# A four-layer conditional residual kernel: one root moved ahead of gathers, two products in banks of their own, and three pieces of VectorE work in other steps

### Which function is being tuned?

```python
x = x + L0(x, cond)   # per token: 16 heads x 32 dims, softmax over the heads, modulated linear before and after
x = x + L1(x, cond)   # low rank (30): U = cond @ W_dec + b_dec; out = x @ (U @ V) + bias
x = x + L2(x, cond)   # modulated linear, demodulated, clipped at +-256
x = x + L3(x, ...)    # below

def L3(x, ...):
    h = ln(ln(x) * pw_g[path] + pw_b[path]) * cp_g[comp] + cp_b[comp]
    t = ln(x) * tm_g[comp] + tm_b[comp];  s = ln(x) * ms_g[scale] + ms_b[scale]
    m, n, r = (x + mlp_ln(state_i) for the 3 states)     # one row for each batch
    cat = concat(w0*h, w1*t, w2*m, w3*n, w4*r, w5*s)     # w = softmax(aw)
    return ln(silu(cat @ W1 + b1) @ W2 + b2) * g + be
```

### Which lines change?

- GpSimd makes the root of the first output norm (tile 0) in step 1 ahead of the next tile's gathers and no longer behind them.
- The last tile's output projection goes to the bank `tp[2]`, the fourth chunk's layer-2 product to `tp[1]`. The first SiLU result lies in `x3s[3]`.
- VectorE makes the low part of W_out in tile 1 and no longer in tile 0.
- The sum that gives U's rows moves from behind step 22 into step 23.
- The MLP rows are multiplied by their gain one step earlier and get their offset one step earlier; the splits of W_o that lay between them go later.
- The mask of the last attention tile comes from a matmul and no longer from a ScalarE copy, and ScalarE makes the high part of the first group (`lift`) inside step T+1 and no longer ahead of it.

```diff
@@ order @@
-    if engine == "ACT":
-        yield "lift", 0
     yield "attend", T + 1
@@ helpers @@
+        def seeded(t):
+            return SEED_AT <= t < T - 1
+        def g_rows(d):
+            return x3s[3][:, :] if d == 0 else g_out[:, :]
+        def o_bank(n):
+            return ps_o[:, :] if n < T - 1 else tp[2][:, :, :].rearrange("p c q -> p (c q)")
+        def y_bank(n):
+            return tp[1][:, :, :].rearrange("p c q -> p (c q)") if n == C - 1 else ps_y[:, :]
@@ PE project_o @@
-                if later(n, 1):
+                if n == T - 1:
+                    pe.wait_ge(mix_step, nth(MIX, "back", T))
+                elif later(n, 1):
                     pe.wait_ge(x1_ready, n)
@@ PE attend @@
-                    if t >= SEED_AT:
+                    if seeded(t):
                         pe.wait_ge(mask_ready, 2 + t - SEED_AT + 1)
...
-                if has(1) and s - 1 < SEED_AT:
+                if has(1) and not seeded(s - 1):
@@ PE chunk @@
-                if later(n, 1):
+                if n == C - 1:
+                    pe.wait_ge(v_ready, T)
+                elif later(n, 1):
                     pe.wait_ge(y_ready, n)
@@ PE refine, turn of tt @@
-                        pe.wait_ge(v_ready, T)
+                        pe.wait_ge(y_ready, C)
                     turn(tt, tp[1]).then_inc(turned["t"], 1)
@@ ACT attend @@
-                    if SEED_AT <= t + 1 < T:
+                    if seeded(t + 1):
...
+                if s == T + 1:
+                    lift(0)
@@ DVE attend @@
+                if s == 23:
+                    dve.wait_ge(u_back, 16 * B)
+                    nc.vector.tensor_tensor(u_t[:, :], u_got[0:B * LOW, :], tab_part[0:B * LOW, :], ALU.add).then_inc(u_step, 1)
@@ DVE between(s) @@
                 if s == 3:
...
-                if s == 4:
                     dve.wait_ge(mlp_step, 12)
                     nc.vector.tensor_tensor(mlp_h2[m, :], mlp_h2[m, :], vec_g[m, :], ALU.mult).then_inc(mlp_step, 1)
-                if s == 5:
+                if s == 4:
                     dve.wait_ge(mlp_step, 13)
                     nc.vector.tensor_tensor(mlp_h2[m, :], mlp_h2[m, :], vec_be[m, :], ALU.add).then_inc(mlp_step, 1)
-                split_low(1, s - 3)
+                for c in {3: (), 4: (0,), 5: (1,), 6: (2, 3)}[s]:
+                    split_low(1, c)
@@ DVE refine @@
+                if c == 1:
+                    split("out")
-                if ahead and k >= 1:
+                elif ahead and k >= 1:
...
+                if c == 1:
+                    layer1_end(g, k - 1)
+                    layer2_end(g, k - 1)
                 if c == 0:
...
-                    split("out")
@@ POOL refine @@
+                if s == 1:
+                    power(LN3, d)
                 if has(-2):
...
-                if has(1) and d < T - 1:
+                if has(1) and 0 < d < T - 1:
                     power(LN3, d)
```

More of the change, by code:

```diff
@@ L615, in product_turned @@
             for n, (x, w_, c) in enumerate(terms):
-                mm = nc.tensor.matmul(out_ps[:, :], w_[:, c, at_], x[:, c], start=n == 0, stop=n == len(terms) - 1)
+                mm = nc.tensor.matmul(out_ps, w_[:, c, at_], x[:, c], start=n == 0, stop=n == len(terms) - 1)
             return mm
@@ L662, in project_o @@
                     pe.wait_ge(table_ready, 6)
-                product_turned(ps_o, slice(fo * P, (fo + 1) * P), (wo_hi, wo_lo), oh[g % 2], ol[g % 2]).then_inc(o_done, 1)
+                product_turned(o_bank(n), slice(fo * P, (fo + 1) * P), (wo_hi, wo_lo), oh[g % 2], ol[g % 2]).then_inc(o_done, 1)
             def column_sum():
@@ L928, in chunk @@
                 else:
-                    product_turned(ps_y, cols, Wt["2"], fh, fl).then_inc(l2_done, 1)
+                    product_turned(y_bank(n), cols, Wt["2"], fh, fl).then_inc(l2_done, 1)
             def low_rank(g):
@@ L968, in turn_g @@
                 else:
-                    pe.wait_ge(mix_step, nth(MIX, "back", T))
-                turn(g_out, tp[2]).then_inc(turned["g"], 1)
+                    pe.wait_ge(x1_ready, T)
+                turn(g_rows(d), tp[2]).then_inc(turned["g"], 1)
             def last_out():
@@ L1225, in layer2_out @@
                     act.wait_ge(const_ready, 4)
-                nc.scalar.activation(y[:, :], ps_y[:, :], ACT.Identity, bias=bias2[:, fo, b:b + 1],
+                nc.scalar.activation(y[:, :], y_bank(n), ACT.Identity, bias=bias2[:, fo, b:b + 1],
                                      scale=scale2[:, fo, b:b + 1]).then_inc(y_ready, 1)
@@ L1256, in silu @@
                 else:
+                    for p in range(3):
+                        act.wait_ge(x1_stored[p], 16 * len(range(p, T, 3)))
+                if d == 1:
                     act.wait_ge(w_lo_ready, 5)
-                nc.scalar.activation(g_out[:, :], ps_3[:, :], ACT.Silu).then_inc(g_ready, 1)
+                nc.scalar.activation(g_rows(d), ps_3[:, :], ACT.Silu).then_inc(g_ready, 1)
             def x3_high(b):
@@ L1382, in x1_end @@
                     dve.wait_ge(demod_ready, 3)
-                nc.vector.scalar_tensor_tensor(xb[n % 3][:, :], ps_o[:, :], demod_t[:, 1, fo, b:b + 1], xb[n % 3][:, :],
+                nc.vector.scalar_tensor_tensor(xb[n % 3][:, :], o_bank(n), demod_t[:, 1, fo, b:b + 1], xb[n % 3][:, :],
                                                ALU.mult, ALU.add).then_inc(x1_ready, 1)
@@ L1581, in prepare @@
                     nc.vector.scalar_tensor_tensor(flat(raw[0]), flat(raw[1]), wv[:, 3:4], flat(raw[0]), ALU.mult, ALU.add).then_inc(x_sum_ready, 1)
-                if s == 22:
-                    dve.wait_ge(u_back, 16 * B)
-                    nc.vector.tensor_tensor(u_t[:, :], u_got[0:B * LOW, :], tab_part[0:B * LOW, :], ALU.add).then_inc(u_step, 1)
                 if s == 22:
@@ L1704, in first_norm @@
                     low("t", b - 1, tp[1])
+                if b == 3:
+                    dve.wait_ge(turned["g"], 1)
                 if later(b, 4):
```

### What did one profiled run look like?

How to read it: one execution, slowest core, us unless ns; L and a number is a source line. 1 busy time by engine, 2 the same in 40 slices (tenths; PEclk the granted TensorE clock), 3 DMA queues, 4 the chain that set the end, 5 groups by cost and what they waited for, 6 DMA issues and landing times.

```text
span 999.5 us, 18149 instructions
## 1 busy us (share of the span) xinstructions
PE 972.3 (97%) x6540; PEld 775.5 (78%) x6540; DVE 664.3 (66%) x1215; ACT 501.4 (50%) x792; POOL 693.6 (69%) x634
## 2 busy tenths in 40 slices
PE   8989999999999899999999999999999999999995
PEld 5667777777787677888888888888888888888884
DVE  6688767688878778666665658566567556664542
ACT  2888878787887544343342443334234324323332
POOL 5656667575775449787777777778768768777861
PEclk8999999999999999999999999999999999999998
DMA  9644664464422562343133243332332233122220
GB/s 291 223 144 126 218 225 150 161 218 139 152 90 81 185 213 87 109 121 119 66 109 106 93 130 100 118 110 66 101 116 90 80 101 126 67 91 108 79 76 23
DMA packets 58558, 125.11 MB, mean 125 GB/s; under 512 B 8052, under 2 KB 12534, under 8 KB 57445
## 3 DMA queue, kind: packets, MB, share of 16 engines
q1 hardware_dynamic: 46116, 80.95, 24.2%
q0 software_dynamic: 11776, 41.95, 13.4%
q10 hardware_dynamic: 576, 1.05, 0.3%
HBM read 105.98 MB, written 17.95 MB: 124 GB/s over the span
## 4 chain that ended last, share of the span: by engine, by line
PE 70%; POOL 9%; issue 8%; DVE 5%; DMA 3%; ACT 3%; SPq 1%; POOLq 0%; DVEq 0%; ACTq 0%
PE ps L609 34%; PE ps_k L676 7%; PE ps_y L616 6%; PE ps_o L616 5%; PE tp L621 4%; PE ps_v L650 2%; PE ps_s L693 2%; DMA xb<-in_x_wide 1%; PE ps_u L725 1%; PE ps_z L940 1%; POOL h L1909 1%; PE tp L952 1%; DMA id_rows<-in_id_rows 1%; PE ps_vt L686 1%; PE ps_t L738 1%
## 5 line engine op out<-in xcount | busy, mean ns | idle before, releaser
L1895 POOL TENSOR_TENSOR rstd<-var_eps,half 128x1 f32<-128x1 f32 x95 | 53.6, 565 | 101.5 <-DVE var_eps L1649 100.7
L1258 ACT ACTIVATE g_out<-ps 128x512 f32<-128x512 f32 x32 | 19.1, 597 | 167.2 <-PE ps L1057 167.2
L1839 POOL TENSOR_TENSOR om<-om,bc 128x512 f32<-128x512 f32 x32 | 41.4, 1292 | 65.1 <-DVE om L1403 65.0
L1076 ACT ACTIVATE at_diag<-at 32x512 f32<-32x512 f32 x128 | 80.3, 628 | 9.2 <-DVE at L1435 7.6
L1655 DVE TENSOR_SCALAR shift_n<-mean_var,rstd 128x1 f32<-128x1 f32 x96 | 20.5, 214 | 96.6 <-POOL rstd L1895 94.2
L1076 ACT ACTIVATE k_diag<-kt 32x512 f32<-32x512 f32 x128 | 80.2, 626 | 1.1
L1826 POOL TENSOR_SCALAR xb<-xb,bias_o 128x512 f32<-128x512 f32 x32 | 52.9, 1653 | 39.9 <-DMA xb<-in_x_wide 39.8
L1212 ACT ACTIVATE h<-h,shift_n,rstd 128x512 f32<-128x512 f32 x32 | 26.1, 816 | 84.7 <-DVE shift_n L1655 84.7
L1635 DVE TENSOR_TENSOR t_lo<-tp,t_hi 128x512 fp32r<-128x512 f32 x64 | 43.8, 684 | 29.8 <-ACT t_hi L1208 29.8
L676 PE MATMUL ps_k<-wk_hi,xh 128*128 128x512 f32 x128 | 54.1, 426 | 0.5 <-DVE xl L1451 0.5
L1955 POOL DMA_INDIRECT path_rows<-in_path,pid x32 | 39.5, 1235 | 19.5 <-POOL pid L1943 19.5
(11 more groups left out here) (317 smaller groups left out, 3193.9 us busy)
## 6 DMA issues: line engine op xcount, KB each, us to landing
raw<-in_dec_w SPq DMA_DIRECT2D x30, 512.0 KB, 5.8
x_in<-in_x_turned SPq DMA_DIRECT2D x32, 256.0 KB, 5.0
xb<-in_x_wide SPq DMA_DIRECT2D x32, 256.0 KB, 3.9
x_dram<-xb SPq DMA_DIRECT2D x32, 256.0 KB, 3.5
xt<-x_dram SPq DMA_DIRECT2D x8, 1024.0 KB, 8.3
out<-o SPq DMA_DIRECT2D x31, 256.0 KB, 2.0
raw<-in_int_W SPq DMA_DIRECT2D x7, 1024.0 KB, 6.9
id_rows<-in_id_rows SPq DMA_DIRECT2D x32, 64.0 KB
```

The costliest lines, as they stand in the source:

```text
L1076: last = nc.scalar.activation(dst[g, :, q, :], src[g, :, :], ACT.Copy)
L1839: nc.gpsimd.tensor_tensor(om[:, :], om[:, :], bc[:, STYLE_O, t // TB, :], ALU.mult).then_inc(mix_step, 1)
L1895: nc.gpsimd.tensor_tensor(rstd[:, k:k + 1], var_eps[:, k:k + 1], half[:, :], ALU.pow).then_inc(norm_step[k], 1)
```

### What were the times without the change?

| what | before |
|---|---|
| median of three runs | 998.87 us |
| the profiled execution: its time, its span | 1001.27 us, 999.5 us |
| PE busy | 972.3 us (97%) |
| DVE, ACT, POOL busy | 664.3 us (66%), 501.4 us (50%), 693.6 us (69%) |
| mean granted clock of TensorE | 0.991 |
| chain that ended last, by engine | PE 70%, POOL 9%, issue 8%, DVE 5%, DMA 3%, ACT 3% |
| a 512-column matmul of the key product, mean | 394 ns and 426 ns (by line and tiles) |
| VectorE, 72.0 to 76.5 us | busy 4.29 of 4.50 us; PE busy 2.49, clock 0.95 |
| TensorE, 76.5 to 80.0 us | busy 3.50 of 3.50 us, clock 0.58 |
| TensorE, 500 to 900 us | busy 400.00 of 400.00 us, clock 1.00 |

### What happened to the run time?

About level: a run takes 0.35% less time than it did.

The kernel after takes 995.12 us (median of 20 runs, 992.66 to 998.39) against 998.86 us before (20 runs): a ratio of 0.9965, with a 95% interval of 0.9955 to 0.9974, so 3.5 us less by the ratio, between 2.6 and 4.5 (the two medians differ by 3.7). The profiled execution took 994.29 us, its span is 992.5 us. That is 7.0 us under the traced one of before, twice that; where the other half comes from is part of what follows.

What follows compares the result with a forecast made beforehand. TensorE was taken to bound the kernel, leaving only its early waits and the clock lost behind them; -3.3 + 0.7 - 1.1 - 1.2 + 0.4 - 0.5 = -5.0 us, a fifth taken off, gave 994.9 us, between 991.5 and 998.8.

Steps and rivals of the forecast that it cites:

- That TensorE bounds the kernel and only its waits can be won: TensorE busy 972 of 999.5 us, never stopping from 500 to 900; only its few waits in the first 400 us are winnable.
- The MLP rows, 3.3 us won and 0.7 given back: At 74 us: 2.0 wait, 0.9 slow scores, 0.4 around them go; 0.7 us lost to VectorE's load in steps 4 to 7.
- The two banks, 1.1 us: End of first part: TensorE's waits for y (0.6 us) and the last output projection's bank (0.5) go, 1.1 us.
- Half of 2.5 us from lift, mask, W_out and root, less 0.4 for the mask matmul: End of first part: about half the waits for at_diag (1.6 us) and tt (0.9) goes, 1.2 us; one added matmul costs 0.4.
- U's sum, 0.5 us: U's sum moved off the chain to ol may save 0.5 of TensorE's 0.7 us.
- A fifth taken off, as removed waits are found again a step later: Whole gain of 5.0 us cut by a fifth, as VectorE or GpSimd is as late as before a step later.
- the forecast's way to a slower kernel: Splits and W_out part land on busy VectorE: two new TensorE waits over 1 us, clock falls behind each; 1001 us.

### Why the forecast of 994.9 us held, and which of its terms did not

The kernel after takes 995.12 us where 994.9 was forecast. **The cause of the gain** is that TensorE waits less at three places of the first 400 us. Laid side by side at full clock, the traces give 0.5 us at the MLP rows (10.48 to 10.00 us for the step), 0.6 us at U's sum (10.4 to 9.8 us) and 1.5 us at the passage between the two parts (128.8 to 127.3 us from the 30th attention output to the fifth tile of the second part): 2.6 us in all, against 3.5 measured (2.6 to 4.5). The passage's part is that of the two banks, the lift and the mask: with only W_out's low part put back it is 1.4 us. With the MLP and U parts alone the kernel took 997.55 us, with all but the MLP part 996.10. The steady second part is where it was: 513.1 and 513.2 us from the fifth tile to the last in two traces of before, 513.3 after.

- **That TensorE bounds the kernel and only its waits can be won: held.** No busy stretch got shorter but by the clock.
- **The MLP rows, 3.3 us won and 0.7 given back, as VectorE had the same work and a longer first step: mis-sized on both sides, and what was given back had another cause.** The wait of 2.0 us did go, but a wait of 1.57 us for `at_diag` stands behind it. It does not come from VectorE's moved work: ScalarE's `at_diag` copies end 3.9 us after the transpose of the step's attention output in every trace, before and after, and the steps ahead take TensorE as long as they did (6.86 us for the one just ahead). TensorE, no longer held at the MLP rows, now comes too early for them. What is left at full clock is 0.5 us. The slow stretch behind the wait costs 1.56 us where it comes (12.04 against 10.48 us, both traces of the unchanged kernel) and not 1.3. The clock fell behind the 2.0 us wait in two of three traces, and in none of the five with the wait of about 1.6; but it also fell in three of eight behind a wait of 1.86 us some 17 us earlier that every version has. So the lower clock is a chance and not a price that every execution pays, and that the shorter gap avoids it isn't shown.
- **The two banks, 1.1 us: mis-sized.** Behind the waits for `y` and for the bank of the last projection, 1.1 us, stood one of 0.73 us for `x_lo`. The banks bring the second part 0.66 us forward. Put back alone they cost 0.3 us in the trace, as a wait for GpSimd in tile 2 of the second part then gets shorter; the kernel took 995.23 us.
- **Half of 2.5 us from lift, mask, W_out and root, less 0.4 for the mask matmul, so 0.8 us: the size came out, but it was laid on the wrong parts.** Lift and mask alone win 0.9 us, the matmul paid for; put back alone they cost 0.4 us in the trace, for the same reason as the banks (the kernel took 996.25 us). W_out's low part won nothing: 2.0 us less in tiles 0 and 1 of the second part, 2.0 us more in tile 2. With it alone put back the kernel took 995.01 us, and the root, which then still stood ahead of the gathers, shows nothing in any tile against the kernel before.
- **U's sum, 0.5 us: held,** with 0.6.
- **A fifth taken off, as removed waits are found again a step later: the kind held, not the size.** The waits of 1.57 us for `at_diag`, 1.84 for `t_lo` and 0.73 for `x_lo` are such. Two are over 1 us, as the forecast's way to a slower kernel had it, but the clock fell behind neither. The terms came to 5.0 us and to 4.0 with the fifth off; the traces give 2.6.

That the time came so close to 994.9 is in part luck: 2.6 us are accounted for, and about 1 us of the measured gain has no cause shown.

Why W_out could not win by moving: VectorE's split takes 2.28 us, and what GpSimd has running then takes 2 us longer (an addition 3.35 for 1.28 us, a gather 2.95 for 1.09), and ends about its own length after the split. By the Trainium skill, "SBUF — State Buffer", section "SBUF: two separate sides", VectorE and GpSimd share a pair of ports, which a VectorE operation with two operands in SBUF holds alone until it ends, against a GpSimd operation that reads SBUF. The trace agrees for the addition, 3.35 us with almost all of the 2.28 us split inside it. The same section says that a DMA issued by GpSimd stalls while VectorE runs an operation in a two-port mode, such as an fp32 copy, as its descriptors can't be written. The gather stalled in the same way here, 2.95 us, beside a subtraction of two operands. So GpSimd loses 2 us wherever the split lies in these tiles, and behind the gather 1.2 us more: its rows land 7.9 us after its start and not 4.6, which makes GpSimd idle for 2.23 us and not 1.18, and the two next gathers take 0.3 us more. With the split in tile 1, TensorE is spared the waits of tile 1, 0.9 us for `tt` and 0.9 us behind it, and comes to tile 2 2.0 us sooner, where the root that GpSimd makes is 1.2 us later, counted from the start of the second part. VectorE waits 2.66 us for that root before it makes `t_lo`, and TensorE 1.84 us for `t_lo`.

The traced executions differ by 7.0 us and not by 3.5 mostly because they differ in clock: 1.56 us behind the MLP wait and 1.5 us between 55 and 66 us stand in one trace of the kernel before and are absent in the other, and the first attention output comes between 45.3 and 48.4 us. By the Trainium skill, "TensorE: Matmul & The Clock Gate", section "What's actually happening", one kernel shows different numbers of slow matmuls from run to run at its start; the traces agree, with a clock of 0.93 and 0.89 over the first 46 us in two executions of the same kernel.

**What stays open.** At full clock the parts add up to 2.6 us, the lower end of the interval. Whether the rest is the clock behind the MLP wait, 1.56 us in some executions, isn't shown, and one record speaks against it: the mean granted clock is 0.993 in 20 runs of after and in 56 later runs of before alike. In the three traces without the passage's part of the change the first attention output came at 46.8 to 48.4 us, in the five with it at 45.3 to 46.8, though no work there differs. Those that came late had the lower clock between 10 and 20 us: 0.52 to 0.77 in the first three, 0.76 to 0.89 in the five. More traces of each would be needed to call that chance.

### What carries over to other kernels?

Before counting a wait as won, look when the inputs of the instructions directly behind it are ready, on whatever engine: here they were ready at 3.9 us of the step either way, and only 0.5 of the 2.0 us was won. A long two-operand VectorE operation cost GpSimd nearly its whole length wherever it lay, so the place to try for it is where GpSimd idles, and not merely where VectorE does; no run here tried that. Parts that meet in one later wait can't be valued by putting them back one at a time. For differences under 0.5% lay two traces side by side by marks, and trace the unchanged kernel twice: of the 7.0 us between the first two traces, 3.6 us stand in three places where the second trace of the unchanged kernel does not have them.

### What did the runs show of the hardware that I had not expected?

- A GpSimd gather issued while VectorE subtracted two 128x2048 operands took 2.95 us instead of 1.09, and its rows landed 7.9 us after its start instead of 4.6; an addition of 128x512 took 3.35 instead of 1.28.
- TensorE's granted clock fell behind an idle gap of 2.01 us in two of three traces, behind one of 1.86 us, 17 us earlier, in three of eight, and behind none of the five gaps of about 1.6 us that took the place of the first; 32 score matmuls took 1.94 us instead of 1.08 behind the 2.01 us gap, and the step 1.56 us more.
